# FFN of the last batches in the idle score banks, the down product opened by transposes, and new instruction orders

**Profiler page.** One profiled execution on the slowest core, in us unless ns is written; L12 is line 12 of the kernel. 1 busy time (PEld: TensorE's weight loads), 2 busy tenths in 40 slices (PEclk: granted clock), 3 DMA queues, 4 the chain that ended last, 5 costly groups with the idle time before them and its releaser, 6 DMA issues.

```text
span 173.8 us, 7197 instructions
## 1 busy us (share of the span) xinstructions
PE 158.5 (91%) x2682; PEld 117.4 (68%) x2682; DVE 148.1 (85%) x480; ACT 120.7 (69%) x267; POOL 87.3 (50%) x171
## 2 busy tenths in 40 slices
...
GB/s 131 186 183 246 46 66 89 110 35 3 106 81 37 85 79 49 79 68 11 87 73 31 40 79 75 37 74 77 75 11 4 2 38 0 34 4 0 62 0 62
DMA packets 19594, 11.11 MB, mean 64 GB/s; under 512 B 3188, under 2 KB 19188, under 8 KB 19560
## 3 DMA queue, kind: packets, MB, share of 16 engines
...
q0 software_dynamic: 192, 0.39, 0.9%
...
## 4 chain that ended last, share of the span: by engine, by line
PE 42%; DVE 22%; issue 19%; POOL 9%; ACT 4%; SPq 1%; DMA 1%; DVEq 0%; POOLq 0%; ACTq 0%
PE soft_pair L938 9%; PE self_bank L938 9%; DVE negmax L826 7%; PE pv_bank L938 7%; PE ffn_bank L938 6%; DVE xn L757 4%; PE cross_bank L938 4%; PE max_pair L938 4%; POOL rstd L481 2%; POOL kparts L500 2%; PE self_bank L942 1%; POOL xres L489 1%; SPq L386 1%; POOL qparts L500 1%; DVE stats L726 1%
## 5 line engine op out<-in xcount | busy, mean ns | idle before, releaser
L826 DVE TENSOR_REDUCE negmax<-max_pair 128x4 f32<-128x1024 f32 (+3 forms) x56 | 49.7, 911 | 1.3 <-PE max_pair L938 0.9
L647 ACT ACTIVATE probs<-soft_pair 128x1024 f32<-128x1024 f32 x40 | 40.9, 1022 | 10.2 <-PE soft_pair L938 9.8
L481 POOL TENSOR_TENSOR rstd<-vareps,exponent 128x2 f32<-128x2 f32 x24 | 16.8, 703 | 34.5 <-DVE vareps L741 34.4
L938 PE MATMUL pv_bank<-probs,vs 128*32 128x128 f32 (+3 forms) x512 | 19.9, 301 | 0.0
L522 POOL TENSOR_TENSOR shared<-shared,tapped 128x256 f32<-128x256 f32 x24 | 17.6, 733 | 2.0
L938 PE MATMUL soft_pair<-ident 128*128 128x128 f32 x98 | 16.5, 311 | 1.7 <-POOL ident L406 1.7
L938 PEld LDWEIGHTS pv_bank<-probs,vs 128*32 128x32 f32 x512 | 13.3, 110 | 5.2 <-issue 0.5
L938 PEld LDWEIGHTS soft_pair<-ident 128*128 128x128 f32 x98 | 15.0, 223 | 2.0 <-POOL ident L406 1.7
L938 PE MATMUL max_pair<-ks,qs 64*64 64x128 bf16 (+3 forms) x512 | 15.8, 230 | 0.0
L938 PE MATMUL soft_pair<-qs,ks 64*64 64x128 bf16 (+3 forms) x512 | 15.8, 230 | 0.0
L938 PE MATMUL max_pair<-later_key,eye 64*64 64x128 bf16 (+1 forms) x224 | 11.1, 236 | 3.2 <-DVE negmax L826 1.8
...
## 6 DMA issues: line engine op xcount, KB each, us to landing
...
qs<-maxparts SPq DMA_DIRECT2D x32, 4.0 KB
...
```

The lines of the kernel that those rows point to most:

```text
L481: nc.gpsimd.tensor_tensor(t["rstd"][b.par][:, :], t["vareps"][:, :], exponent[:, :], ALU.pow).then_inc(rstd_done[n], 1)
L647: nc.scalar.activation(probs[b.par][u][:, :, :], soft_pair[:, :].rearrange("p (r x) -> p r x", r=2), ACT.Exp).then_inc(exp_done, 1)
L826: nc.vector.tensor_reduce(negmax[:, :, first:first + n, t], of_unit(max_pair, 64 * t + 64, n, at), AX.X, ALU.max, negate=True).then_inc(ma ...
L938: return nc.tensor.matmul(out, lhsT, rhs, start=start, stop=stop, skip_group_check=True)
```

**Old kernel.**

- median of 3 runs: 175.96 us (175.27 to 176.22)
- profiled execution: 175.56 us, span 173.8 us
- TensorE matmuls, weight loads: 158.5 us (91%), 117.4 us (68%)
- VectorE, ScalarE, GpSimd: 148.1 (85%), 120.7 (69%), 87.3 us (50%)
- chain that ended last: PE 42%, DVE 22%, issue 19%, POOL 9%, ACT 4%

**Task.**

```python
x = x + _L0_attn_ref(_layernorm(x), Wqkv, Wproj, bproj)
x = x + _L0_xattn_ref(_layernorm(x), ctx_1024, Wq, Wk, Wv, Wo)
x = x + _L0_ffn_ref(_layernorm(x), Wr, router_bias, Wg, Wu, Wd, conv_w, conv_b)
# _L0_ffn_ref, for the normalised rows x:
scores = sigmoid(x @ Wr); _, idx = top_k(scores + router_bias, 2)
w = take_along_axis(scores, idx); w = w / (sum(w) + 1e-09); cw = scatter(w, idx)
hid = silu(einsum('th,ehi->tei', x, Wg)) * einsum('th,ehi->tei', x, Wu)   # 4 experts of 64
routed = einsum('te,teh->th', cw[:, :4], einsum('tei,eih->teh', hid, Wd))
routed = routed + cw[:, 4:5] * x + cw[:, 6:7] * x + cw[:, 7:8] * relu(x)
return routed + causal_depthwise_conv(x, conv_w) + conv_b                 # 4 taps
```

**Modification.** Batch 7's FFN moves from the self bank to the first bank of soft_pair. In batches 5, 6 and 7 the second gate/up product has a bank of its own, in max_pair or soft_pair, and no longer waits for the first to be read. The down product of each tile starts with a transpose of the convolution output and adds the two products of the hidden units to it, in place of ending with a product with the identity. The orders of all engines are written anew; only their ends are shown.

```diff
 BANK_USE = {
...
-    "self": "self.0 self.2 self.3 self.4 self.5 self.6 self.7 ffn.3 ffn.5 ffn.7",
+    "self": "self.0 self.2 self.3 self.4 self.5 self.6 self.7 ffn.3 ffn.5",
...
 "sp"
-        store_out.1.0 hi_q.7.0 lo_q.7.0 mid_q.7.0 send_max.6.0 send_max.7.0 store_out.2.0 store_out.3.0
-        store_out.5.0 store_out.4.0 store_out.6.0 store_out.7.0
+        lo_q.7.0 send_max.6.0 store_out.0.0 store_out.2.0 send_max.7.0 store_out.1.0 store_out.3.0 store_out.5.0
+        store_out.4.0 store_out.6.0 store_out.7.0
 "pool"
-        skip.5.2 conv.5.3 base.4.0 hid.5.0 hid.5.1 base.5.0 rstd3.7.0 sig.6.0 conv.6.0 conv.6.1 conv.6.2
-        conv.6.3 conv.7.0 sig.7.0 hid.6.0 hid.6.1 conv.7.1 conv.7.2 conv.7.3 skip.6.0 hid.7.0 skip.7.0 hid.7.1
-        skip.6.2 skip.7.2 base.6.0 base.7.0
+        skip.5.2 base.4.0 base.5.0 hid.5.1 conv.5.3 conv.6.0 rstd3.7.0 conv.6.1 sig.6.0 conv.6.2 conv.6.3
+        conv.7.0 hid.6.0 sig.7.0 conv.7.1 hid.6.1 conv.7.2 skip.6.0 conv.7.3 skip.7.0 hid.7.0 hid.7.1 skip.6.2
+        skip.7.2 base.6.0 base.7.0
 "dve"
-        gate.5.1 div2.7.3 times_up.5.1 finish.4.0 x2.7.0 stats3.7.0 var3.7.0 route.6.0 route.6.1 norm3.7.0
-        gate.6.0 finish.5.0 times_up.6.0 route.6.2 route.6.3 route.6.4 route.6.5 route.6.6 route.6.7 gate.6.1
-        route.7.0 route.7.1 times_up.6.1 gate.7.0 times_up.7.0 route.7.2 route.7.3 route.7.4 route.7.5 route.7.6
-        route.7.7 gate.7.1 times_up.7.1 finish.6.0 finish.7.0
+        gate.5.1 times_up.5.1 x2.7.0 stats3.7.0 var3.7.0 route.6.0 route.6.1 route.6.2 route.6.3 norm3.7.0
+        gate.6.0 times_up.6.0 route.6.4 route.6.5 route.6.6 route.6.7 gate.6.1 times_up.6.1 route.7.0 route.7.1
+        route.7.2 route.7.3 route.7.4 route.7.5 gate.7.0 route.7.6 route.7.7 gate.7.1 times_up.7.0 times_up.7.1
+        finish.4.0 finish.5.0 finish.6.0 finish.7.0
 "pe"
-        ffn_x_t.6.0 o_proj.7.0 ffn_router.6.0 ffn_hid_t.5.0 ffn_gate_up.6.0 ffn_down.5.0 ffn_x_t.7.0
-        ffn_gate_up.6.1 ffn_router.7.0 ffn_gate_up.7.0 ffn_hid_t.6.0 ffn_gate_up.7.1 ffn_down.6.0 ffn_hid_t.7.0
+        ffn_x_t.6.0 o_proj.7.0 ffn_router.6.0 ffn_hid_t.5.0 ffn_gate_up.6.0 ffn_gate_up.6.1 ffn_down.5.0
+        ffn_x_t.7.0 ffn_router.7.0 ffn_gate_up.7.0 ffn_gate_up.7.1 ffn_hid_t.6.0 ffn_down.6.0 ffn_hid_t.7.0
         ffn_down.7.0
...
+        LATE = B - 3
+
         def bank_of(stage, b):
+            if stage == "ffn" and b.c == B - 1:
+                return soft_pair[:, 0:512]
...
+        def gate_bank(b, t):
+            if t == 0 or b.c < LATE:
+                return bank_of("ffn", b)
+            return (max_pair[:, 0:512], max_pair[:, 512:1024], soft_pair[:, 512:1024])[b.c - LATE]
...
             def ffn_x_t(b, _):
                 pe.wait_ge(xn_done[3], b.count(2, 2))
+                if b.c == B - 1:
+                    pe.wait_ge(exp_done, SOFT_N * B)
                 wait_bank(pe, "ffn", b)
...
             def ffn_gate_up(b, t):
                 if t == 0:
                     pe.wait_ge(tanr_done, b.count(1, 1))
-                else:
+                elif b.c < LATE:
                     pe.wait_ge(hid0_done, b.count(2, 1))
-                mm(bank_of("ffn", b)[:, :], x3T[b.par][:, KC - 1 + t * P:KC - 1 + (t + 1) * P], w_gate_up).then_inc(pe_gate_up, 1)
+                elif b.c < B - 1:
+                    pe.wait_ge(max_read, PER_BATCH * B)
+                mm(gate_bank(b, t)[:, :], x3T[b.par][:, KC - 1 + t * P:KC - 1 + (t + 1) * P], w_gate_up).then_inc(pe_gate_up, 1)
...
             def ffn_down(b, _):
                 pe.wait_ge(hidT_done, b.count(1, 1))
                 pe.wait_ge(shared_done, b.count(KC, KC))
                 for t in range(T):
                     o = bank_of("ffn", b)[:, t * C:(t + 1) * C]
+                    nc.tensor.transpose(o, shared[b.par][:, t * P:(t + 1) * P], ident[:, :])
                     for i in range(2):
-                        mm(o, hidT[b.par][:, i, t * P:(t + 1) * P], w["down"][:, i * C:(i + 1) * C], start=i == 0, stop=False)
-                    ins = mm(o, shared[b.par][:, t * P:(t + 1) * P], ident[:, :], start=False)
+                        ins = mm(o, hidT[b.par][:, i, t * P:(t + 1) * P], w["down"][:, i * C:(i + 1) * C], start=False, stop=i == 1)
                 ins.then_inc(pe_down, 1)
```

More of the change, by code:

```diff
@@ L44 @@
-        hi_k.6.0 hi_q.6.0 lo_q.6.0 mid_q.6.0 send_max.5.0 store_out.0.0 lo_k.7.0 hi_k.7.0 zero_max.7.0 mid_k.7.0
-        store_out.1.0 hi_q.7.0 lo_q.7.0 mid_q.7.0 send_max.6.0 send_max.7.0 store_out.2.0 store_out.3.0
-        store_out.5.0 store_out.4.0 store_out.6.0 store_out.7.0
+        hi_q.0.0 mid_q.0.0 hi_k.1.0 mid_k.1.0 hi_q.1.0 mid_k.2.0 mid_q.1.0 send_max.0.0 mid_q.2.0 hi_q.2.0
+        hi_k.2.0 send_max.1.0 mid_q.3.0 lo_k.3.0 lo_q.3.0 zero_max.3.0 mid_k.3.0 hi_k.3.0 hi_q.3.0 zero_max.4.0
@@ L47 @@
+        mid_k.4.0 send_max.2.0 hi_k.4.0 hi_q.4.0 lo_k.4.0 lo_q.4.0 mid_q.4.0 send_max.3.0 hi_k.5.0 mid_k.5.0
+        lo_k.5.0 hi_q.5.0 zero_max.5.0 lo_q.5.0 mid_q.5.0 send_max.4.0 mid_k.6.0 lo_k.6.0 zero_max.6.0 hi_k.6.0
+        hi_q.6.0 lo_q.6.0 mid_q.6.0 send_max.5.0 mid_k.7.0 hi_k.7.0 zero_max.7.0 lo_k.7.0 hi_q.7.0 mid_q.7.0
+        lo_q.7.0 send_max.6.0 store_out.0.0 store_out.2.0 send_max.7.0 store_out.1.0 store_out.3.0 store_out.5.0
+        store_out.4.0 store_out.6.0 store_out.7.0
     """,
@@ L48 @@
     "pool": """
[L49 to L58, removed]
@@ L59 @@
-        skip.5.2 conv.5.3 base.4.0 hid.5.0 hid.5.1 base.5.0 rstd3.7.0 sig.6.0 conv.6.0 conv.6.1 conv.6.2
-        conv.6.3 conv.7.0 sig.7.0 hid.6.0 hid.6.1 conv.7.1 conv.7.2 conv.7.3 skip.6.0 hid.7.0 skip.7.0 hid.7.1
-        skip.6.2 skip.7.2 base.6.0 base.7.0
+        routes.0.0 pattern.0.0 rstd1.0.0 rstd1.1.0 ones.0.0 ones.0.1 heads.0.0 rbias.0.0 causal.0.0 bias.0.0
+        bias.1.0 rstd2.0.0 rstd1.2.0 rstd1.3.0 lo_k.0.0 lo_q.0.0 rstd2.1.0 eye.0.0 rstd1.4.0 bias.2.0 bias.3.0
+        bias.4.0 lo_q.1.0 rstd2.2.0 lo_k.1.0 rstd2.3.0 lo_q.2.0 rstd1.5.0 lo_k.2.0 lo_k.3.0 rstd1.6.0 lo_q.3.0
@@ new lines @@
+        lo_k.4.0 bias.5.0 rstd3.0.0 rstd2.4.0 conv.0.0 conv.0.1 conv.0.2 lo_q.4.0 lo_k.5.0 sig.0.0 rstd2.5.0
+        skip.0.0 hid.0.0 hid.0.1 rstd1.7.0 bias.6.0 conv.0.3 rstd3.1.0 skip.0.2 lo_q.5.0 base.0.0 lo_k.6.0
+        conv.1.0 sig.1.0 rstd2.6.0 skip.1.0 conv.1.1 conv.1.2 conv.1.3 lo_q.6.0 hid.1.0 hid.1.1 bias.7.0
+        skip.1.2 base.1.0 lo_k.7.0 rstd3.2.0 rstd3.3.0 rstd2.7.0 sig.2.0 sig.3.0 lo_q.7.0 skip.2.0 skip.2.2
+        skip.3.0 conv.2.0 conv.2.1 hid.2.0 conv.2.2 conv.2.3 conv.3.0 hid.2.1 rstd3.4.0 base.2.0 conv.3.1
@@ L62 @@
+        conv.3.2 conv.3.3 skip.3.2 sig.4.0 conv.4.0 base.3.0 hid.3.0 hid.3.1 conv.4.1 conv.4.2 skip.4.0 conv.4.3
+        rstd3.5.0 skip.4.2 hid.4.0 hid.4.1 rstd3.6.0 sig.5.0 conv.5.0 conv.5.1 conv.5.2 skip.5.0 hid.5.0
+        skip.5.2 base.4.0 base.5.0 hid.5.1 conv.5.3 conv.6.0 rstd3.7.0 conv.6.1 sig.6.0 conv.6.2 conv.6.3
+        conv.7.0 hid.6.0 sig.7.0 conv.7.1 hid.6.1 conv.7.2 skip.6.0 conv.7.3 skip.7.0 hid.7.0 hid.7.1 skip.6.2
+        skip.7.2 base.6.0 base.7.0
     """,
     "act": """
-        clear_v.0.0 clear_v.0.2 clear.0.0 clear.0.3 clear.0.1 xnT.0.0 xnT.1.0 act_q.0.0 act_q.1.0 act_kv.0.0
@@ L65 @@
[L65 to L84, removed]
+        clear_v.0.2 clear_v.0.3 clear.0.0 clear.0.3 clear_v.0.0 xnT.0.0 xnT.1.0 act_q.0.0 act_q.1.0 act_kv.0.0
@@ new lines @@
+        act_kv.1.0 hi_k.0.0 clear.0.1 o1T.0.0 clear.0.4 clear.0.2 clear.0.5 o1T.1.0 vs.0.0 clear_v.0.1 mid_k.0.0
+        x2nT.0.0 xnT.2.0 hi_q.0.0 act_q.2.0 mid_q.0.0 hi_k.1.0 act_kv.2.0 vs.1.0 x2nT.1.0 mid_k.1.0 o1T.2.0
+        hi_q.1.0 xnT.3.0 mid_q.1.0 hi_k.2.0 act_q.3.0 mid_k.2.0 act_kv.3.0 vs.2.0 x2nT.2.0 max_hi.0.0 hi_q.2.0
+        o1T.3.0 mid_q.2.0 hi_k.3.0 xnT.4.0 vs.3.0 act_q.4.0 exp.0.0 exp.0.1 act_kv.4.0 x2nT.3.0 exp.0.2 hi_q.3.0
+        max_hi.1.0 exp.0.3 mid_k.3.0 mid_q.3.0 hi_k.4.0 exp.0.4 exp.1.0 o1T.4.0 exp.1.1 exp.1.2 mid_k.4.0
@@ new lines @@
+        exp.1.3 exp.1.4 vs.4.0 xnT.5.0 max_hi.2.0 act_q.5.0 x3T.0.0 x2nT.4.0 tanh_r.0.0 tap.0.0 act_kv.5.0
+        hi_q.4.0 tanh_g.0.0 mid_q.4.0 exp.2.0 tap.0.1 tap.0.2 hi_k.5.0 exp.2.1 exp.2.2 o1T.5.0 tanh_g.0.1
+        mid_k.5.0 max_hi.3.0 exp.2.3 exp.2.4 vs.5.0 xnT.6.0 relu7.0.0 skip.0.0 exp.3.0 x2nT.5.0 act_q.6.0
+        hi_q.5.0 skip.0.1 hidT.0.0 exp.3.1 mid_q.5.0 act_kv.6.0 exp.3.2 exp.3.3 x3T.1.0 hi_k.6.0 max_hi.4.0
+        tap.1.0 o1T.6.0 tanh_r.1.0 mid_k.6.0 vs.6.0 exp.3.4 tanh_g.1.0 tap.1.1 tap.1.2 xnT.7.0 x2nT.6.0
@@ new lines @@
+        act_q.7.0 hi_q.6.0 skip.1.0 skip.1.1 tanh_g.1.1 mid_q.6.0 exp.4.0 act_kv.7.0 exp.4.1 hi_k.7.0 relu7.1.0
+        hidT.1.0 max_hi.5.0 mid_k.7.0 exp.4.2 exp.4.3 o1T.7.0 exp.4.4 exp.5.0 vs.7.0 x2nT.7.0 x3T.2.0 x3T.3.0
+        hi_q.7.0 tanh_r.2.0 tanh_r.3.0 exp.5.1 mid_q.7.0 tanh_g.2.0 exp.5.2 skip.2.0 skip.2.1 relu7.2.0
+        max_hi.6.0 exp.5.3 tap.2.0 tap.2.1 tanh_g.2.1 tanh_g.3.0 exp.5.4 relu7.3.0 tap.2.2 tap.3.0 exp.6.0
+        exp.6.1 hidT.2.0 tap.3.1 skip.3.0 exp.6.2 skip.3.1 tap.3.2 x3T.4.0 exp.6.3 tanh_r.4.0 max_hi.7.0 tap.4.0
```

(46 more changed lines are left out.)

60 lines of the change are left out of this document (28 added, 32 removed).

**Estimate beforehand.** The prediction took the body as bound by full TensorE and VectorE, the tail by a bank and GpSimd. Gains of 0.6 us (tail) and 0.8 (body) sum to 1.4, giving 174.6 us, range 172.7 to 176.4.

**After the run.** The edit saved 1.2% of the run time.

The changed kernel takes 173.2 us (median of 4 runs, 172.88 to 173.45) against 175.62 us for the kernel before in the same runs (4 runs): ratio 0.9875, 95% interval 0.9851 to 0.99. It is faster by 2.4 us. The span of the profiled execution goes from 173.8 to 171.6 us.

A forecast was written before the change was run, and what follows sets the result against it.

The forecast's parts named there:

- the tail's term: End of the kernel, FFN of batches 6 and 7: freed bank and filled GpSimd idle time take 0.6 us off.
- the body's: Down products of eight batches: transposes save TensorE 2.1 us, of which perhaps 0.8 us shows, as VectorE is as full.
- The two limits of the tail: Tail: bank waits, costing batch 7's transposes some 0.6 us and second gate/up product about 2, and GpSimd's full row.
- it works without a gap: Tail, GpSimd from its rstd at 158.02 to 170.92: no idle time and unchanged work, so 2 us can't be had in full.
- the idle 0.63 us: GpSimd ahead of its rstd at 158.02: idle 0.63 us, to be filled by batch 6's first convolution step.
- the step that was priced at 0.6: Tail, GpSimd: batch 6's first convolution step moves ahead of the rstd, filling 0.63 us idle; 0.6 us off the tail.
- 2.1 forecast: Down products: two of twelve instructions of some 0.13 us dropped, in eight batches, 2.1 us less of TensorE.
- The rival: Body: new orders put a 0.3 us wait into each of eight batches, 2.4 us, giving 177.0 us; slower had chance 0.18.

**Why the prediction was right on the side and too small in size.**

The time, 173.2 us, lies in the range that was given (172.7 to 176.4), and faster was the side forecast. The gain was put at 1.4 us: 0.6 in the tail (from the last softmax exponential to the last addition) and 0.8 in the body ahead of it. It came out at 2.4 us; in the profiled runs 1.19 us lie in the tail and 1.06 ahead of it, so the tail's term was short by 0.59 us and the body's by 0.26.

**The main cause.** The last 15 to 18 us are paced by GpSimd, which does convolution, routing sums, weighting of hidden units and residuals of the last batches, and its new order for them is worth 0.93 of the tail's 1.19 us. With all of the change but that order the kernel took 174.72 us, 0.9958 of the kernel before in place of 0.9875, and the tail was 0.93 us longer. The second cause is the transposes that open the down product: without them the ratio was 0.9951. Taken out singly the two cost 0.83 and 0.76 points, more together than the 1.25 points gained, so the prices can't be added up. The banks are the condition, not the gain: alone they gave 1.0017, and with GpSimd's new end order on top of them 1.0044.

**The two limits of the tail.** The prediction said that a bank and GpSimd both hold the tail, and that the free bank gives batch 7's transposes 0.6 us and its second gate/up product 2, which GpSimd's full row keeps from the end. That was right as far as it goes: with the banks alone the transposes came 0.77 us earlier against the last exponential, and the tail was the same to 0.05 us. The product came only 0.28 us earlier, as in the old order it stands behind a wait of 1.50 us for GpSimd. In the whole change the wait for the bank is gone too, but the transposes start 9.01 us behind the start of the last exponential, against 8.89 before: TensorE does other work first.

**The step that failed: "it works without a gap".** The prediction took GpSimd's row of work from batch 7's rstd on as solid, and gave the tail only the idle 0.63 us ahead of that rstd, to be filled with batch 6's first convolution step. The row was not solid. GpSimd's rows of batches 6 and 7, before:
```profile
158.89 0.73 POOL L517 TENSOR_SCALAR shared<-x3T,W 128x256 f32<-128x256 f32 x1
159.77 2.46 POOL L522 TENSOR_TENSOR shared<-shared,tapped 128x256 f32<-128x256 f32 x3
162.22 0.56 POOL L517 TENSOR_SCALAR shared<-x3T,W 128x256 f32<-128x256 f32 x1
...
164.05 2.47 POOL L522 TENSOR_TENSOR shared<-shared,tapped 128x256 f32<-128x256 f32 x3
166.48 0.19 POOL L545 TENSOR_TENSOR cskip<-cw 128x2 f32<-128x2 f32 x1
```
and after:
```profile
157.99 0.72 POOL L533 TENSOR_TENSOR shared<-shared,tapped 128x256 f32<-128x256 f32 x1
158.68 0.20 POOL L549 TENSOR_SCALAR sig<-tanr 128x16 f32<-128x16 f32 x1
158.86 1.65 POOL L533 TENSOR_TENSOR shared<-shared,tapped 128x256 f32<-128x256 f32 x2
160.49 0.55 POOL L528 TENSOR_SCALAR shared<-x3T,W 128x256 f32<-128x256 f32 x1
...
161.77 0.72 POOL L533 TENSOR_TENSOR shared<-shared,tapped 128x256 f32<-128x256 f32 x1
162.45 0.60 POOL L541 TENSOR_TENSOR hid<-hraw,cw 128x256 f32<-128x256 f32 x1
163.02 0.72 POOL L533 TENSOR_TENSOR shared<-shared,tapped 128x256 f32<-128x256 f32 x1
163.71 0.19 POOL L556 TENSOR_TENSOR cskip<-cw 128x2 f32<-128x2 f32 x1
163.89 0.73 POOL L533 TENSOR_TENSOR shared<-shared,tapped 128x256 f32<-128x256 f32 x1
164.57 0.20 POOL L556 TENSOR_TENSOR cskip<-cw 128x2 f32<-128x2 f32 x1
```
Three convolution additions, each of which waits for the one ahead of it, take 2.46 us, though one takes 0.72: 2.46 - 3 x 0.72 = 0.30 us, about 0.15 for each that waits. In the new order other steps stand between them, and the row of after has such a gap once. From the start of an addition to the start of the step behind it, the six take 4.88 us before and 4.37 after: 0.51 us that the prediction put at nothing.

The tail's 1.19 us add up so. From the rstd's start to the end of the last base addition GpSimd takes 12.90 us before (158.02 to 170.92) and 11.44 after (157.32 to 168.76). Of these 1.46 us, 0.88 are batch 6's first convolution step (158.89 to 159.77), which now stands ahead of the rstd; the rstd starts 0.36 us later against the last exponential for it. That leaves 0.52 us for the step that was priced at 0.6. The gaps between the additions give 0.51, and 0.16 us are spread over the other steps and the last addition. The kernel with all of the change but GpSimd's end order shows the same from the other side: its six additions take 4.89 us again. In the kernel with the banks alone they take 4.88, and in one with GpSimd's new end order and the old orders up to the tail 4.39.

The Trainium skill (GPSIMD Engine Reference, section 2.1, Instruction dispatch) says that completion gates what waits for the instruction's semaphore and does not hold back the next Pool instruction; by that rule, independent steps close up and dependent ones don't, and the trace agrees (two weightings of hidden units, independent of each other, took 1.19 us where one takes 0.61).

What stands behind a wait counts as well. In a kernel with the new orders in the tail only, two convolution additions (1.60 us) stood behind GpSimd's wait for routing weights, and it took 0.9945 of the kernel before; with the two ahead of the wait it took 0.9894, and the tail was 1.07 us shorter.

**The transposes.** One instruction for two was right, and 0.8 us a fair size. With identity products in place of the transposes TensorE was busy 156.8 us against 155.0 in the two profiles, so the transposes take 1.8 us off it (2.1 forecast). That kernel took 174.31 us, 0.9951; against 0.9875 that is 0.76 points, some 1.3 us, and by the two intervals it may be 0.7 to 2.0; the two profiled spans differ by 0.78 us. In the tail they give 0.27 us: without them batch 7's down product, not GpSimd, ended last. In the body, from the last exponential of batch 0 to that of batch 7, four profiles without transposes took 97.88 to 98.46 us and five with them 97.12 to 98.17: about half a microsecond between the means, on a scatter of one, as the two kernels that keep the old orders up to the tail took 98.17 and 97.12.

**The orders of the body.** The rival, that the new orders add a wait in every batch, did not come true; nor did they help as far as these runs can tell. With the old orders up to the tail, the new ones in it and GpSimd's two additions ahead of their wait the kernel took 173.16 us. Of the 1.06 us ahead of the tail, a part goes to the transposes; how large it is the scatter of the body does not let one say, as the profile of before took 98.46 us there and two kernels with the same instructions in it 97.88 and 98.00.

**What stays open.** How the 1.06 us ahead of the tail divide between the transposes and the scatter. And what the banks are worth by themselves under the new orders: the run without them (181.48 us) added a wait of 2.48 us on GpSimd and had half of TensorE's clock to the end.
